# First layer with features on the partitions, its rows turned only for statistics

### What is the reference?

```python
# layer 0: N = 50000 nodes, E = 12500 edges, 128 features; dst is sorted
agg = segment_sum(edge_attr, dst, N)
h = concat([x, agg, broadcast(u)], axis=1)
h = layer_norm(relu(h @ W1 + b1), g1, be1)
h = layer_norm(relu(h @ W2 + b2), g2, be2)
x = layernorm(x + h @ W3 + b3)
# layer 1: two SAGE convolutions over the same edges
def sage(x, W_l, b_l, W_r):
    out = segment_mean(x[src], dst) @ W_l.T + b_l + x @ W_r.T
    return out / max(norm(out), 1e-12)
h = relu(sage(relu(sage(x, ...0)), ...1))
x = layernorm(x + h)
```

### What was edited?

The first layer is computed with the weights as the stationary operand and the turned x (and the edge sums, read with a stride of four elements) streamed by 512 columns, so its output has the features on the partitions. The bias, now one value for each partition, goes into ScalarE's activation with the ReLU; the product that added it is gone, and with it a row of the prepared bias table. The activation writes r1T itself (three buffers), so ScalarE's copy of the turned r1 is gone. Rows of r1 are turned back into bank 3 at the start of TensorE's round, and VectorE takes their statistics from that bank. The waits on the copy become waits on the activation or on the statistics.

```diff
--- before.py
+++ after.py
@@ -168,17 +168,18 @@
         raw = spare[:, 0:6 * F].rearrange("p (w f) -> p w f", w=6)
         be_wide, brow, scaled = [spare[:, (6 + 2 * i) * F:(8 + 2 * i) * F].rearrange("p (w f) -> p w f", w=2)
                                  for i in range(3)]
-        bias_wide, bias_tmp = [spare[:, (12 + 3 * i) * F:(15 + 3 * i) * F].rearrange("p (w f) -> p w f", w=3) for i in range(2)]
+        bias_wide, bias_tmp = [spare[:, (12 + 2 * i) * F:(14 + 2 * i) * F].rearrange("p (w f) -> p w f", w=2) for i in range(2)]
         centre = spare[:, 18 * F:19 * F]
-        bias_part = spare[:, 19 * F:19 * F + 9 * F // 2].bitcast(BF16).rearrange("p (a w f) -> p a w f", a=3, w=3)
+        bias_part = spare[:, 19 * F:22 * F].bitcast(BF16).rearrange("p (a w f) -> p a w f", a=3, w=2)
         w1u = sb("w1u", [D_U, F])
         u_col = sb("u_col", [D_U, 1])
         u_wide = sb("u_wide", [D_U, P])
-        cols = sb("cols", [P, 4])
+        cols = sb("cols", [P, 5])
+        b1_col = sb("b1_col", [P, 1])
         bias2 = sb("bias2", [P, F])
         bias3 = sb("bias3", [P, J, F])
         identity = sb("identity", [P, P])
-        bias_rows = sb("bias_rows", [96, 3, F], BF16)
+        bias_rows = sb("bias_rows", [96, 2, F], BF16)
         ones3 = sb("ones3", [96, P], BF16)
 
 
@@ -230,8 +231,10 @@
         rows = sb("rows", [P, 3, J, F])
 
         early = wide[:, 0:10 * G].rearrange("p (b r n) -> p b r n", b=5, r=2)
-        xT, r1T = [early[:, b] for b in range(2)]
-        r1, z2, h1 = [early[:, b].rearrange("p r (j f) -> p r j f", j=J) for b in (2, 3, 4)]
+
+        xT = early[:, 0]
+        r1T = early[:, 1:3].rearrange("p b r n -> p (b r) n")
+        z2, h1 = [early[:, b].rearrange("p r (j f) -> p r j f", j=J) for b in (3, 4)]
         junk = sb("junk", [P, 4, F])
         ssq = sb("ssq", [P, 2, J])
 
@@ -287,12 +290,12 @@
                 sp.dma_start(w1e, A["L0_gnn_W1"][F:2 * F, :]).then_inc(weights_in, 16)
                 sp.dma_start(w1u[:, :], A["L0_gnn_W1"][2 * F:2 * F + D_U, :]).then_inc(weights_in, 16)
                 sp.dma_start(u_col[:, :], A["L0_gnn_u"].rearrange("a d -> d a")).then_inc(weights_in, 16)
-                for i, name in enumerate(["g1", "be1", "g2", "be2"]):
+                for i, name in enumerate(["g1", "be1", "g2", "be2", "b1"]):
                     sp.dma_start(cols[:, i:i + 1], A["L0_gnn_" + name].rearrange("(d a) -> d a", a=1)).then_inc(weights_in, 16)
                 for i, name in enumerate(["b2", "b3"]):
                     row = A["L0_gnn_" + name].rearrange("(a d) -> a d", a=1)
                     sp.dma_start(brow[:, i, :], row.to_broadcast([P, F])).then_inc(weights_in, 16)
-                for i, name in enumerate(["L1_gnn_b_l0", "L1_gnn_b_l1", "L0_gnn_b1"]):
+                for i, name in enumerate(["L1_gnn_b_l0", "L1_gnn_b_l1"]):
                     row = A[name].rearrange("(a d) -> a d", a=1)
                     sp.dma_start(bias_wide[0:96, i, :], row.to_broadcast([96, F])).then_inc(weights_in, 16)
 
@@ -364,7 +367,7 @@
                     pe.transpose(bank[0][:, i * F:(i + 1) * F], raw[:, 2 + i, :], identity[:, :])
                 pe.wait_ge(prep_v, 2)
 
-                pe.matmul(bank[1][:, 0:F], u_wide[:, :], w1u[:, :], start=True, stop=True)
+                pe.matmul(bank[1][:, 0:F], w1u[:, :], u_wide[:, :], start=True, stop=True)
 
                 pe.matmul(bank[2][:, 0:F], centre[:, :], scaled[:, 0, :], start=True, stop=True)
                 pe.matmul(bank[2][:, F:2 * F], centre[:, :], scaled[:, 1, :], start=True, stop=True)
@@ -397,7 +400,7 @@
                 last.then_inc(prep_v, 1)
                 dve.wait_ge(prep_p, 5)
                 V.tensor_copy(wbuf[:, 4:8, :], bank[0][:, :].rearrange("p (w f) -> p w f", w=4))
-                link(V.tensor_tensor(bias_wide[0:96, 2], bank[1][0:96, 0:F], bias_wide[0:96, 2], ALU.add))
+                V.tensor_tensor(b1_col[:, :], bank[1][:, 0:1], cols[:, 4:5], ALU.add)
 
                 link(V.tensor_copy(bias_part[0:96, 0], bias_wide[0:96]))
                 link(V.tensor_tensor(bias_tmp[0:96], bias_wide[0:96], bias_part[0:96, 0], ALU.subtract))
@@ -447,8 +450,8 @@
         ea_in = [sem(f"ea_in{s}") for s in range(2)]
         x_turned, y1_ready, r1_turned, y2_ready, z2_turned, y3_ready, x1_turned, z_ready, ea_turned = [sem(c) for c in (
             "x_turned", "y1_ready", "r1_turned", "y2_ready", "z2_turned", "y3_ready", "x1_turned", "z_ready", "ea_turned")]
-        xT_done, r1_done, r1T_done, r2_done, r2T_done, x1T_done, std_done, ssq_done = [sem(c) for c in (
-            "xT_done", "r1_done", "r1T_done", "r2_done", "r2T_done", "x1T_done", "std_done", "ssq_done")]
+        xT_done, r1_done, r2_done, r2T_done, x1T_done, std_done, ssq_done = [sem(c) for c in (
+            "xT_done", "r1_done", "r2_done", "r2T_done", "x1T_done", "std_done", "ssq_done")]
         ln1_raw, ln2_raw, ln3_raw, var_done, inv_done = [sem(c) for c in ("ln1_raw", "ln2_raw", "ln3_raw", "var_done", "inv_done")]
         agg_done, z2_done, v3_done, h1_done, xb_done, x1_centred, x1_done = [sem(c) for c in (
             "agg_done", "z2_done", "v3_done", "h1_done", "xb_done", "x1_centred", "x1_done")]
@@ -554,12 +557,20 @@
                     return S.upto(n, *NODES)
 
                 def body(at):
+                    n = at.i - 2
+                    if S.kind(n) is not None:
+                        at.wait(pe, r1_done, lambda i: i - 1)
+                        at.wait(pe, r2T_done, lambda i: i - 4)
+                        at.wait(pe, ln1_raw, lambda i: i - 2)
+                        for j in range(J):
+                            mm = pe.transpose(bank[3][:, j * F:(j + 1) * F], r1T[:, n % 3, j * F:(j + 1) * F], identity[:, :])
+                        mm.then_inc(r1_turned, 1)
                     n = at.i - 3
                     if S.kind(n) is not None:
-                        at.wait(pe, r1T_done, lambda i: i - 2)
+                        at.wait(pe, r1_done, lambda i: i - 2)
                         at.wait(pe, z2_done, lambda i: i - 3)
                         for j in range(J):
-                            mm = pe.matmul(bank[2][:, j * F:(j + 1) * F], r1T[:, n % 2, j * F:(j + 1) * F], w2c, start=True, stop=True)
+                            mm = pe.matmul(bank[2][:, j * F:(j + 1) * F], r1T[:, n % 3, j * F:(j + 1) * F], w2c, start=True, stop=True)
                         mm.then_inc(y2_ready, 1)
                     n = at.i - 1
                     if S.kind(n) is not None:
@@ -568,25 +579,15 @@
                         at.wait(pe, r1_done, lambda i: i - 1)
                         if edge:
                             at.wait(pe, agg_done, lambda i: S.upto(i - 1, "edge"))
-                        pe.matmul(bank[1][:, :], ones3[:, :], on_all(bias_rows[:, 2]), start=True, stop=False)
-                        for j in range(J):
-                            to = bank[1][:, j * F:(j + 1) * F]
-                            mm = pe.matmul(to, xT[:, n % 2, j * F:(j + 1) * F], w1x, start=False, stop=j == J - 1 and not edge)
-                            if edge:
-                                sums = aggT[:, (n % 6) // 3, :].rearrange("p (i j) -> p j i", j=J)[:, j, :]
-                                mm = pe.matmul(to, sums, w1e, start=False, stop=j == J - 1)
+                        to = bank[1][:, :].rearrange("p (j i) -> p j i", j=J)
+                        mm = pe.matmul(to, w1x, xT[:, n % 2, :].rearrange("p (j i) -> p j i", j=J), start=True, stop=not edge)
+                        if edge:
+                            sums = aggT[:, (n % 6) // 3, :].rearrange("p (i j) -> p j i", j=J)
+                            mm = pe.matmul(to, w1e, sums, start=False, stop=True)
                         mm.then_inc(y1_ready, 1)
                     if at.i == 1:
                         pe.wait_ge(ends_ready, 1)
                         pe.transpose(bank[7][:, 0:P], ends, identity[:, :]).then_inc(ends_done, 1)
-                    n = at.i - 2
-                    if S.kind(n) is not None:
-                        at.wait(pe, r1_done, lambda i: i - 1)
-                        at.wait(pe, r1T_done, lambda i: i - 2)
-                        at.wait(pe, r2T_done, lambda i: i - 4)
-                        for j in range(J):
-                            mm = pe.transpose(bank[3][:, j * F:(j + 1) * F], r1[:, n % 2, j, :], identity[:, :])
-                        mm.then_inc(r1_turned, 1)
                     n = at.i
                     if S.kind(n) is not None:
                         if S.kind(n) == "edge":
@@ -629,7 +630,7 @@
                     n = at.i - 4
                     if S.kind(n) is not None:
                         at.wait(pe, r2_done, lambda i: i - 3)
-                        at.wait(pe, r1T_done, lambda i: min(i - 1, L1))
+                        at.wait(pe, ln1_raw, lambda i: min(i - 1, L1))
                         for j in range(J):
```

(14 more changed lines are left out.)

### What does the profiler show before the change?

One profiled execution on the slowest core, in us unless ns is written; L12 is line 12 of the kernel. 1 busy time (PEld: TensorE's weight loads), 2 busy tenths in 40 slices (PEclk: granted clock), 3 DMA queues, 4 the chain that ended last, 5 costly groups with the idle time before them and its releaser, 6 DMA issues. The chain is left out here.

```text
span 1516.7 us, 37304 instructions
## 1 busy us (share of the span) xinstructions
PE 1159.7 (76%) x8989; PEld 1103.6 (73%) x9014; DVE 1154.5 (76%) x3544; ACT 1108.6 (73%) x4266; POOL 1009.9 (67%) x965
## 2 busy tenths in 40 slices
PE   1799999999999999999995677777365565445552
PEld 0699999999999999999995666666364455435552
DVE  3698898888888897877874689999667778445662
ACT  0367777777777789999997688888679997334543
POOL 2377777777777665556554777777367776887775
PEclk9999999999999999999998899999889987666775
DMA  4344444444434344343432788888578886333441
GB/s 115 104 131 137 135 130 134 138 132 138 132 128 135 118 133 134 131 144 127 143 123 103 227 270 265 268 265 270 188 220 251 252 258 192 108 100 117 131 131 41
DMA packets 142051, 242.61 MB, mean 160 GB/s; under 512 B 29765, under 2 KB 31815, under 8 KB 141845
## 3 DMA queue, kind: packets, MB, share of 16 engines
q1 hardware_dynamic: 129173, 216.85, 44.3%
q0 software_dynamic: 12800, 24.85, 6.2%
HBM read 146.47 MB, written 96.54 MB: 160 GB/s over the span
## 5 line engine op out<-in xcount | busy, mean ns | idle before, releaser
L854 POOL TENSOR_TENSOR x<-v,ln_raw 128x512 f32<-128x512 f32 x123 | 128.9, 1048 | 202.2 <-DVE inv L763 200.8
L995 PE MATMUL bank<-wbuf,x1T 128*128 128x128 f32 x1184 | 217.9, 313 | 0.0
L967 PE MATMUL bank<-identity,rows 128*128 128x128 f32 x592 | 105.5, 307 | 141.6 <-ACT x1T L1016 112.9
L995 PEld LDWEIGHTS bank<-wbuf,x1T 128*128 128x128 f32 x1184 | 206.1, 229 | 8.6
L1118 POOL TENSOR_TENSOR xg<-v,xg 128x512 f32<-128x512 f32 x123 | 156.4, 1272 | 83.6 <-DVE v L1060 81.3
L967 PEld LDWEIGHTS bank<-identity,rows 128*128 128x128 f32 x592 | 75.7, 158 | 158.0 <-issue 73.2
L730 DVE BATCH_NORM_STATS2 ln_raw<-results 128x6 f32<-128x256 f32 x492 | 182.3, 417 | 3.7 <-ACT results L684 3.7
L1023 ACT ACTIVATE junk<-bank 128x128 f32<-128x128 f32 x592 | 156.6, 287 | 30.3 <-PE bank L998 30.3
L1033 ACT ACTIVATE x<-xg,nmean,inv 128x128 f32<-128x128 f32 x392 | 162.6, 506 | 11.5 <-DVE nmean L1073 11.5
L862 POOL TENSOR_TENSOR xb<-xg,bias 128x512 f32<-128x512 f32 x123 | 159.5, 1297 | 5.9 <-PE bank L599 5.9
L779 DVE SCALAR_TENSOR_TENSOR v<-bank,inv,xb 128x128 f32<-128x128 f32 x492 | 137.9, 343 | 28.3 <-PE bank L606 27.8
(11 more groups left out here) (161 smaller groups left out, 3451.6 us busy)
## 6 DMA issues: line engine op xcount, KB each, us to landing
x_table<-x SPq DMA_DIRECT2D x122, 256.0 KB, 2.1
h_table<-results SPq DMA_DIRECT2D x122, 256.0 KB, 2.1
rows<-h_table SPq DMA_DIRECT2D x122, 256.0 KB, 3.9
xg<-x_table SPq DMA_DIRECT2D x122, 256.0 KB, 3.5
xg<-in_x_dram SPq DMA_DIRECT2D x97, 256.0 KB, 2.7
out_dram<-x SPq DMA_DIRECT2D x97, 256.0 KB, 3.2
inv_count<-inv_line SPq DMA_DIRECT2D x50, 256.0 KB, 3.9
rows<-x_table SPq DMA_DIRECT2D x25, 256.0 KB, 4.9
```

What stands on the lines that cost most here:

```text
L967: mm = pe.transpose(bank[0][:, j * F:(j + 1) * F], rows[:, n % 3, j, :], identity[:, :])
L995: mm = pe.matmul(zb[:, j * F:(j + 1) * F], x1T[:, n % 2, j * F:(j + 1) * F], wr_e if edge else wr1, start=False, stop=j == J - 1 and not edge)
```

### How fast was the old version?

| | us |
|---|---|
| median of 3 runs | 1518.82 (1518.1 to 1519.36) |
| profiled execution, its own time | 1518.55 |
| its span | 1516.7 |
| PE busy | 1159.7 (76%) |
| PEld (weight loads) busy | 1103.6 (73%) |
| DVE busy | 1154.5 (76%) |
| ACT busy | 1108.6 (73%) |
| POOL busy | 1009.9 (67%) |

### What was predicted before the run?

The prediction took a gapless TensorE to bound the first phase, then a closed loop with ScalarE's z2 copy. Node rounds 13 us plus some 15 for the triples made 28 us slower: 1547 us, range 1508 to 1578.

### Faster or slower?

Change in run time: +3.5%.

The changed kernel takes 1572.52 us (median of 4 runs, 1571.2 to 1572.95) against 1519.09 us measured beside it: a ratio of 1.0352, 95% interval 1.034 to 1.0364, some 53 us slower.

What follows compares the result with a forecast made beforehand.

Steps and rivals of the forecast that it cites:

- The loop: First phase: r1's turn, now first in TensorE's round, waits for ScalarE's late z2 copy, formerly hidden by two products (2.01 us).
- The node round: First phase, rounds with node groups alone: 6.04 us against 5.76, 0.28 lost in each of 48, 13 us.
- The triples: 25 sets of three rounds with an edge group: 0.2 to 1.1 us lost each, 5 to 27 us.
- some 15 us: The share of the 28 us sum taken for the 25 sets of three rounds, from an estimated 5 to 27 us.
- the dear end: Edge product in the first phase: the stride's price at twice a product's 0.90 us, the upper limit; the lower was nothing.
- VectorE's statistics out of PSUM: First phase, VectorE: reading statistics from PSUM was said to stay off the loop; no size was given.
- The other side: First phase: hand-offs shorter, loop hidden, about 0.2 us a node round and 0.8 a triple saved, 30 us, 1489 us; faster 0.20.

### Why was the prediction right, and its size too small?

**The main cause.** The change put the turn of r1 at the head of TensorE's round, where it must wait for ScalarE's copy of z2 out of the same PSUM bank; that copy comes late in ScalarE's round, behind a copy that needs x turned later in the same TensorE round. This closed a loop of 6.18 us a round, where TensorE's own work takes 5.50 (node rounds with the turn put back). With the turn alone put back behind the first-layer product, the kernel took 1534.09 us in place of 1572.52; with the turn alone moved to the head of the kernel before, that one went from 1517.99 to 1597.49 us. With z2 turned into another bank in the rounds that hold only node groups, and the turn left at the head, it took 1543.52 us, and those rounds came down to 5.51: the shared bank is what makes the place costly there.

**The second cause.** The strided stream of the edge sums costs 1.79 us where an unstrided one of the same size takes 0.86, in 25 rounds. Streamed without the stride, the kernel took 1548.27 us. The Trainium skill's page "SBUF — State Buffer" (section "Door 1: The DMA port swizzle") says that each access that crosses to a new 16-byte line of SBUF pays a penalty. Four float32 are 16 bytes, so here every element is on another line, and the 0.93 us agree with a penalty; no run here shows which memory access pays it. The same passage gives "4 fp32" as how far one can stride for free; if a step of four is meant by that, the 0.93 us differ from it, and the measurement decides. With the turn put back and the stride gone together, the kernel took 1511.13 us against 1517.12 for the kernel before.

**The loop, foreseen.** The prediction read from the order of work that two products had hidden the wait, and no longer would. The trace after shows just this: TensorE starts the turn 0.13 us after the copy of z2 ends, and ScalarE idles 0.98 us for x.

**The node round, mis-sized.** A round that holds node groups alone was to be 6.04 us against 5.76 and is 6.18, 0.42 lost and not 0.28. The terms, from start to start: turn 0.46 (0.43 foreseen), products 0.89 and 0.86 (0.90 each), turn of x until ScalarE starts 0.64 (0.71), ScalarE from there to the end of the copy of z2 3.20 (3.10), and 0.13 from that to TensorE's next turn, which the sum had left out. Times 48 rounds, 20 us and not 13; the stretch behind the last edge group grew by 22.6.

**The triples, mis-sized.** Each three rounds with one edge group were to lose 0.2 to 1.1 us, bracketed by a strided product that costs nothing more or twice; some 15 us entered the sum. They lost 1.29 on average (19.40 to 20.69), 31 us over 24 of them. The stride came out at the dear end: without it 0.94 came back. This middle of a bracket is the largest error of the sum: 28 us were forecast and 53 measured. Where the triples are steady, from the eighth on, the rounds tell more. The one with the edge product does not get longer (8.4 to 8.5 us before, 8.2 to 8.3 after), because the stride takes what the layout saves there. The short one, in which the convolution's product falls away, goes from 4.65 to 6.15, the length of the loop.

**What stayed off the path.** The prediction said that VectorE's statistics out of PSUM stay off this loop. They do: in the node round of the changed kernel they end 3.2 us before the turn of z2 that waits for them. They also take no longer there, 417 ns (median of one) from PSUM against 418 from SBUF in the kernel before. But they now wait for the turn of the same round, where they used to read rows a round old. With the turn put back later, this formed a second loop, through VectorE's fixed order to the next second-layer product: 5.35 us in the short round, which took 4.65 in the kernel before. The prediction had not looked for it. It is still there with the stride gone too, so the 23 us between 1534.09 and 1511.13 are the stride's, and the second loop holds back part of the gain; no run took it away, so how much is open.

**The other side.** The strongest case for a gain was that the hand-offs would hide and TensorE's saved work come through, for 1489 us. With the turn put back and the stride gone it comes through, but as 6 us and not 30: node rounds go from 5.76 to 5.50 us, some 12 us over 48 (7 of them show in the stretch behind the last edge group), and the triples stay level on average (19.34 against 19.40). From the eighth triple on, the round with the edge product saves about 1.0 us and the round that is neither this nor the short one 0.2, and the second loop takes 0.7 back; the first seven triples are together 7 us slower than before, and no run shows why.

### What carries over to other kernels?

When an instruction moves to the head of an in-order engine's round, list what it waits for and where in the other engine's round that is produced; add the ring from start to start, hand-offs included, and compare it with the engine's own work. Two stages that share a PSUM bank tie their places in the round together, whoever uses the bank first. Where one price decides a sum and no row shows it, forecast by the dear end as well as the middle. When a step reads this round's output in place of a buffer that is a round old, look for what stands behind it in its engine's order: a wait that costs nothing in one round can close a loop in a shorter one.

### What did the runs show of the hardware?

As the streamed operand of a product with 128x128 weights, 128x512 float32 with a step of four elements took 1.79 us, without it 0.86, with TensorE's granted clock at 1.00 in both. ScalarE's activation with a bias for each partition took 692 ns (median) for 128x512 out of PSUM, where the one without took 615 in the kernel before, which gives back part of the copy saved. The Trainium skill's page "ScalarE: Activation LUTs" (section "What ACT_TABLE_LOAD costs") puts each pointer operand at some 93 ns; the 77 ns here are of that size.
